# Linear attention's first layer norm: variance as token columns, root and reciprocal on four columns, spread by a product with ones

## What was changed

The squares become the stationary operand and one column of `ones` the moving one, so that each group of 128 tokens gives its variances as one column with tokens on the partitions: eight products with one column each in place of two with 512. Root and reciprocal work on 128x4. VectorE then multiplies the identity with each of the four columns into four diagonal matrices side by side (128x512), and a product of `ones` with these puts the reciprocal of each token on all partitions in PSUM. The factor 1/256 of `ones` in this product is made up for in the scale of the root. The spread stands behind query 5 in TensorE's program, and the product that gives y reads it from PSUM. The identity is a sixth load of 64 KB before the first pass.

```diff
+class TurnedNorm:
...
+        self.std, self.rstd, self.diag = sb("std", [P, BLK // P]), sb("rstd", [P, BLK // P]), sb("diag", [P, BLK // P, P])
...
+    def tensor_var(self, pe, n, psum):
+        pe.wait_ge(self.square_ready, n + 1 + START)
+        for g in range(BLK // P):
+            for k in range(KD):
+                mm = self.nc.tensor.matmul(psum[:, g:g + 1], self.square[:, k, P * g:P * g + P], self.ones[:, 0:1], start=(k == 0), stop=(k == KD - 1))
+        mm.then_inc(self.var_ready, 1)
+
+    def tensor_spread(self, pe, n, psum):
+        pe.wait_ge(self.diag_ready, n + 1 + START)
+        self.nc.tensor.matmul(psum, self.ones[:], self.diag[:].rearrange("p g t -> p (g t)"), start=True, stop=True).then_inc(self.spread_ready, 1)
...
+    def scalar_std(self, act, n, psum):
+        act.wait_ge(self.var_ready, n + 1 + START)
+        act.wait_ge(self.rstd_ready, n + START)
+        self.nc.scalar.activation(self.std[:], psum[:, 0:BLK // P], ACT.Sqrt, bias=self.eps[:], scale=1.0 / (D * D)).then_inc(self.std_ready, 1)
...
+    def vector_diag(self, dve, n):
+        dve.wait_ge(self.std_ready, n + 1 + START)
+        self.nc.vector.reciprocal(self.rstd[:], self.std[:]).then_inc(self.rstd_ready, 1)
+        dve.wait_ge(self.rstd_ready, n + 1 + START)
+        shape = [P, BLK // P, P]
+        self.nc.vector.tensor_tensor(self.diag[:], self.ident[:].unsqueeze(1).broadcast_to(shape), self.rstd[:].unsqueeze(2).broadcast_to(shape),
+                                     ALU.mult).then_inc(self.diag_ready, 1)
+
+    def vector_out(self, dve, n, out, psum):
+        dve.wait_ge(self.spread_ready, n + 1 + START)
+        self.nc.vector.tensor_tensor(out, self.centre[:], psum.unsqueeze(1).broadcast_to([P, KD, BLK]), ALU.mult).then_inc(self.done, 1)
...
-        norm, tail = Norm(nc, ctx, "l0_norm", ones), Norm(nc, ctx, "l0_tail", ones)
+        ident = sb("l0_ident", [P, P])
+        norm, tail = TurnedNorm(nc, ctx, "l0_norm", ones, ident), Norm(nc, ctx, "l0_tail", ones)
...
-                            norm.tensor_var(pe, n, var_ps[:])
+                            norm.tensor_var(pe, n, var_ps)
                             if n < last_n:
                                 query(n + 1, 5, bank[3])
+                            norm.tensor_spread(pe, n, var_ps[:])
+                            if n < last_n:
                                 query(n + 1, 6, bank[6])
                                 query(n + 1, 7, bank[7])
...
+                            norm.vector_diag(dve, n)
                             dve.wait_ge(t_ready, 2 * n - 1 + START if n > first_n else START)
-                            norm.vector_out(dve, n, norm.centre, y[:])
+                            norm.vector_out(dve, n, y[:], var_ps[:])
```

More of the change, by code:

```diff
@@ L160, in vector, with __init__, sb, tensor_mean @@
         self.vector_out(dve, n, z, out)
+class TurnedNorm:
+    def __init__(self, nc, ctx, name, ones, ident):
+        self.nc, self.ones, self.ident = nc, ones, ident
+        sem = lambda s: ctx.semaphore(f"{name}_{s}")
+        self.mean_ready, self.centre_ready, self.square_ready, self.var_ready = (sem(s) for s in ("mean_ready", "centre_ready", "square_ready", "var_ready"))
+        self.std_ready, self.rstd_ready, self.diag_ready = sem("std_ready"), sem("rstd_ready"), sem("diag_ready")
+        self.spread_ready, self.done = sem("spread_ready"), sem("done")
+        def sb(part, shape):
+            return ctx.enter_context(nc.sbuf_tensor(f"{name}_{part}", shape, F32))
+        self.square, self.centre = sb("square", [P, KD, BLK]), sb("centre", [P, KD, BLK])
+        self.std, self.rstd, self.diag = sb("std", [P, BLK // P]), sb("rstd", [P, BLK // P]), sb("diag", [P, BLK // P, P])
+        self.eps = sb("eps", [P, 1])
+    def tensor_mean(self, pe, z, z_ready, z_value, mean_psum):
+        pe.wait_ge(z_ready, z_value + START)
+        for k in range(KD):
+            mm = self.nc.tensor.matmul(mean_psum, self.ones[:], z[:, k], start=(k == 0), stop=(k == KD - 1))
+        mm.then_inc(self.mean_ready, 1)
+    def tensor_var(self, pe, n, psum):
+        pe.wait_ge(self.square_ready, n + 1 + START)
+        for g in range(BLK // P):
+            for k in range(KD):
+                mm = self.nc.tensor.matmul(psum[:, g:g + 1], self.square[:, k, P * g:P * g + P], self.ones[:, 0:1], start=(k == 0), stop=(k == KD - 1))
[3 more added lines that the diff above has]
+        self.nc.tensor.matmul(psum, self.ones[:], self.diag[:].rearrange("p g t -> p (g t)"), start=True, stop=True).then_inc(self.spread_ready, 1)
+    def scalar_square(self, act, n):
+        act.wait_ge(self.centre_ready, n + 1 + START)
+        self.nc.scalar.activation(self.square[:], self.centre[:], ACT.Square).then_inc(self.square_ready, 1)
+    def scalar_std(self, act, n, psum):
+        act.wait_ge(self.var_ready, n + 1 + START)
+        act.wait_ge(self.rstd_ready, n + START)
+        self.nc.scalar.activation(self.std[:], psum[:, 0:BLK // P], ACT.Sqrt, bias=self.eps[:], scale=1.0 / (D * D)).then_inc(self.std_ready, 1)
+    def vector_centre(self, dve, n, z, mean_psum):
+        dve.wait_ge(self.mean_ready, n + 1 + START)
+        self.nc.vector.tensor_tensor(self.centre[:], z[:], mean_psum.unsqueeze(1).broadcast_to([P, KD, BLK]),
+                                     ALU.subtract).then_inc(self.centre_ready, 1)
+    def vector_diag(self, dve, n):
[8 more added lines that the diff above has]
+        self.nc.vector.tensor_tensor(out, self.centre[:], psum.unsqueeze(1).broadcast_to([P, KD, BLK]), ALU.mult).then_inc(self.done, 1)
@@ L227, in _ @@
                         if b == 0:
-                            for dst, name in ((wk, "wk"), (wv, "wv"), (bk, "bk"), (bv, "bv"), (gather, "d_gather")):
+                            for dst, name in ((wk, "wk"), (wv, "wv"), (bk, "bk"), (bv, "bv"), (gather, "d_gather"), (ident, "ident")):
                                 sp.dma_start(dst[:], io[name]).then_inc(first_in, 16)
@@ L244, in _ @@
                             nc.gpsimd.memset(x[:, :, :, 0:PAD], 0.0).then_inc(x_padded, 1)
-                            nc.gpsimd.memset(norm.eps[:], 1e-5).then_inc(cleared, 1)
+                            nc.gpsimd.memset(norm.eps[:], 1e-5 / (D * D)).then_inc(cleared, 1)
                             nc.gpsimd.memset(tail.eps[:], 1e-5).then_inc(cleared, 1)
@@ L254, in _ @@
                         if b == 0:
-                            act.wait_ge(first_in, 16 * 5 + START)
+                            act.wait_ge(first_in, 16 * 6 + START)
                             for dst, name in ((cols, "l0_cols"), (pick, "l0_pick"), (wq, "wq"), (wo, "wo"), (w1, "w1"), (w2, "w2")):
@@ L267, in _ @@
                         if b == 0:
-                            dve.wait_ge(first_in, 16 * 5 + START)
+                            dve.wait_ge(first_in, 16 * 6 + START)
                             dve.wait_ge(cleared, 6 + START)
@@ L293, in _ @@
                         if b == 0:
-                            pe.wait_ge(first_in, 16 * 5 + START)
+                            pe.wait_ge(first_in, 16 * 6 + START)
                             pe.wait_ge(cleared, 6 + START)
@@ L479, in one_block @@
                             nc.scalar.preload_act_table(ACT.Sqrt)
-                            norm.scalar_std(act, n, var_ps[:])
+                            norm.scalar_std(act, n, var_ps)
                             if n < last_n:
```

## The program it belongs to

```python
B, S, D, H, DH, FF = 2, 2048, 256, 16, 64, 1024
def _layer_norm(x, g, b):
    m = jnp.mean(x, axis=-1, keepdims=True)
    v = jnp.mean(jnp.square(x - m), axis=-1, keepdims=True)
    return (x - m) * jax.lax.rsqrt(v + 1e-05) * g + b
Q = jax.nn.elu(q) + 1.0
K = jax.nn.elu(k) + 1.0
KV = jnp.einsum('bshd,bshm->bhdm', K, v)
Z = 1.0 / (jnp.einsum('bshd,bhd->bsh', Q, K.sum(axis=1)) + EPS)
o = jnp.einsum('bshd,bhdm,bsh->bshm', Q, KV, Z).reshape(b, s, H * DH)
attn_out = o @ Wo + bo
x = _layer_norm(src + attn_out, g1, be1)          # the norm that is changed
y = jax.nn.gelu(x @ W1 + b1, approximate=False) @ W2 + b2
return _layer_norm(x + y, g2, be2)
```

## Where the time went without the edit

| | |
|---|---|
| median of the runs | 4448.15 us |
| the profiled execution: its time, its span | 4443.86 us, 4442.0 us |
| PE (TensorE) busy, share of the span | 3924.3 us, 88% |
| DVE (VectorE) busy | 2307.5 us, 52% |
| ACT (ScalarE) busy | 1933.2 us, 44% |
| mean granted TensorE clock | 0.96 of full speed |
| PE stop ahead of L427, last block of the second batch | 6.53 us |
| DVE reciprocal of 128x8 elsewhere (L1625) | 198 ns |
| DVE reciprocal of l_norm_rstd (L150), 8 times | 3353 ns each |

### Its profile

The page is one execution under the profiler, slowest core; times in us unless marked ns, Lnnn a source line. Parts: engine busy times, 40 slices in busy tenths (PEclk is TensorE's granted clock), DMA queues, the critical chain, the costliest instruction groups (busy, mean ns, idle before and its releaser), DMA issues. The chain is left out here.

```text
span 4442.0 us, 148097 instructions
## 1 busy us (share of the span) xinstructions
PE 3924.3 (88%) x66004; PEld 2652.0 (60%) x66005; DVE 2307.5 (52%) x3463; ACT 1933.2 (44%) x2831; POOL 1450.9 (33%) x1335
## 2 busy tenths in 40 slices
PE   8999798986898864999999999899999999889988
PEld 4433243334345534888788788788787888734433
DVE  4434453443311143766666766666666766624338
ACT  2333223332111113666666666566565666622224
POOL 0000000000400023666666666566565666500001
PEclk9999899996899986999999999999999999989999
DMA  3000000004101122000000000000000000010001
GB/s 124 5 0 0 4 15 0 1 0 179 40 11 37 38 76 78 10 9 11 11 8 11 11 7 11 10 9 11 11 8 11 11 7 11 10 66 28 19 0 38
DMA packets 76179, 105.32 MB, mean 24 GB/s; under 512 B 7408, under 2 KB 58416, under 8 KB 73264
## 3 DMA queue, kind: packets, MB, share of 16 engines
q1 hardware_dynamic: 65328, 73.54, 4.8%
q10 hardware_dynamic: 7168, 14.17, 0.8%
q0 software_dynamic: 3072, 8.39, 0.6%
HBM read 68.16 MB, written 27.92 MB: 22 GB/s over the span
## 5 line engine op out<-in xcount | busy, mean ns | idle before, releaser
L661 POOL MEMSET c_zeros<- 128x256 f32 x1 | 0.3, 311 | 1052.1 <-POOLq L51 1052.1
L1552 DVE TENSOR_TENSOR d_rhs_lv<-d_qk,d_ex 128x256 f32<-128x256 f32 x386 | 262.8, 733 | 0.0
L2145 PE MATMUL f_bank<-f_y,f_w 128*128 128x512 f32 x512 | 225.8, 597 | 15.4 <-DVE f_y L2190 15.4
L1207 POOL TENSOR_TENSOR d_lhs_diag<-d_kb,d_ex 128x512 f32<-128x512 f32 x65 | 147.4, 2268 | 118.8 <-ACT d_exs L1344 114.3
L2145 PEld LDWEIGHTS f_bank<-f_y,f_w 128*128 128x128 f32 x512 | 97.3, 191 | 142.2 <-issue 125.9
L1581 DVE COPY_PREDICATED d_UQ<-d_level_masks,d_Z 128x256 f32<-128x256 uint32 x256 | 99.2, 439 | 151.6 <-issue 115.5
L1224 POOL TENSOR_TENSOR d_MMi<-d_MM,d_masks 128x512 f32<-128x512 f32 x64 | 81.8, 1278 | 244.6 <-ACT d_MM L1348 244.6
L1810 PE MATMUL d_f<-d_wv,d_h 128*64 128x512 f32 x512 | 130.0, 605 | 30.4 <-DVE d_qk L1539 30.2
L1211 POOL TENSOR_TENSOR d_lhs_lv<-d_kb,d_ex 128x256 f32<-128x256 f32 x193 | 151.1, 796 | 0.0
L1241 POOL TENSOR_TENSOR d_kqG<-d_qk,d_exs 128x1024 f32<-128x1024 f32 x64 | 150.8, 2357 | 0.0
L912 DVE TENSOR_TENSOR c_r_hid<-c_r_sl,c_bank 128x512 f32<-128x512 f32 x40 | 27.5, 687 | 234.5 <-PE c_bank L835 127.0
(11 more groups left out here) (373 smaller groups left out, 10536.8 us busy)
## 6 DMA issues: line engine op xcount, KB each, us to landing
sorted_in<-c_zeros SPq DMA_DIRECT2D x1, 5248.0 KB, 27.0
c_r_in<-sorted_in SPq DMA_DIRECT2D x40, 128.0 KB, 2.0
sorted_out<-c_r_y ACTq DMA_DIRECT2D x40, 128.0 KB, 1.7
c_gate<-in_expert_gate SPq DMA_DIRECT2D x9, 512.0 KB, 13.8
c_up<-in_expert_up SPq DMA_DIRECT2D x9, 512.0 KB, 14.6
c_down<-in_expert_down SPq DMA_DIRECT2D x9, 512.0 KB, 14.9
d_xb<-x SPq DMA_DIRECT2D x34, 128.0 KB, 2.7
d_x_res<-x SPq DMA_DIRECT2D x33, 128.0 KB, 2.5
```

Of the source, the lines that this page charges most:

```text
L1207: nc.gpsimd.tensor_tensor(lhs_diag[:], kb2[p][:, c], ex[:, 4], ALU.mult)
L1552: last = nc.vector.tensor_tensor(rhs_lv[:, l, :, j].rearrange("p h (m t) -> p h m t", t=half), blocks(qk2[p][:, c, :, j], half)[:, :, :, 1 ...
L2145: mm = nc.tensor.matmul(dst[m % 2][:], w[:, k, P * m:P * m + P], y2[:, k], start=(k == 0), stop=(k == KD - 1))
```

## On the chip

The edit hardly moved the run time (-0.2%).

The changed kernel takes 4439.82 us (median of 19 runs, 4430.13 to 4449.12) against 4448.66 us for the kernel before (median of 19, 4440.45 to 4458.59): ratio 0.998, 95% interval 0.9972 to 0.9988, 8.8 us less. The profiled execution took 4440.68 us, against 4443.86 us before.

A forecast was written before the change was run, and what follows sets the result against it. TensorE was taken to set the pace, stopping for y; 6 us from six middle blocks and 2 us from two last ones, less 0.5 us for the sixth load, gave 7.5 us less: 4440.5 us, range 4432 to 4448.

The forecast's parts named there:

- The likeliest outcome: Whole kernel: time within 0.2% of the kernel before, chance 0.54; faster by over 0.2% had 0.38, slower 0.08.
- TensorE sets the pace, and stops 2.24 us in a middle block for y: Ahead of the first feed-forward product, TensorE waits 2.24 us in a middle block because y is not ready.
- Root, reciprocal and diagonal take 0.2, 0.2 and 0.65 us: After the variance: root on 4 columns 0.2 us, reciprocal 0.2, diagonal 0.65, ready near 380.2.
- 1.0 us less in each of six middle blocks: Middle blocks: feed-forward starts at 384.5 instead of 385.44, 1.0 us less in each of six, 6 us.
- Sixteen short products at an estimated 0.12 us each, 1.95 us: New variance on TensorE: sixteen one-column records bound by weight loads, 0.12 us each at full clock, 1.95 us together.
- The strongest way to the slower side: Short products take 0.25 us and hold the clock down: 1.4 us net per block, near 4459 us; slower by over 0.2%: 0.08.
- 1 us less in each of the two last blocks: Last blocks of a batch, where the chain itself counts: about 1 us less each, 2 us together.
- 0.5 us for the sixth load: At the kernel's start: the sixth load may add 0.5 us.

## Looking back

### Why the prediction was right

The forecast was 4440.5 us, with 7.5 us of gain; measured were 4439.82 us and 8.8 us of gain (ratio 0.998, interval 0.9972 to 0.9988). The likeliest outcome was said to be a change of less than 0.2%; the measured one lies on that line. The main cause of the gain is that the reciprocal over 512 columns, 3.35 us, left the chain from the variance to y, for a reciprocal of 0.18 us, a diagonal of 0.69 us and a spread. With that long reciprocal alone put back behind the spread, the kernel took 4466.37 us against 4445.13 us of the kernel before on the same chip; with it alone taken out of the kernel before, 4412.07 us. In what follows a block's length runs from the start of z, the sum that goes into the norm, to the start of the next denominators. A middle block is one of the six in which TensorE has queries of the next block to do.

- **TensorE sets the pace, and stops 2.24 us in a middle block for y.** This held. Without the long reciprocal and without extra work the feed-forward started 6.87 us behind the variance, TensorE's work without a gap, instead of 9.28 us. By the block's length the stop was worth 2.52 us, somewhat more than the idle time that its row shows.
- **Root, reciprocal and diagonal take 0.2, 0.2 and 0.65 us.** They took 0.26, 0.18 and 0.69 us. The spread began 1.26 us behind the root's start, which is what the prediction had.
- **1.0 us less in each of six middle blocks.** Measured 0.95 us, the same in all six once the clock is set aside: y 1.69 us sooner, 0.74 us of it lost because TensorE is still at its queries. Of the 2.52 us that the long reciprocal alone is worth in such a block, 1.57 us go to the spread.
- **Sixteen short products at an estimated 0.12 us each, 1.95 us.** The term was 0.24 us too large: they took 1.71 us, 0.107 us each, and cost no more than the four long records. The estimate halved 0.245 us, a quarter of a row in which four of the router's loads take 0.98 us at a granted clock of 0.50. But that row runs to the end of the last load, which lasts 0.33 us, and overlaps what follows; from start to start these loads are 0.214 us apart. The short products of the changed kernel, and their loads, start 0.112 us apart at full clock. The Trainium skill, page "TensorE: Matmul & The Clock Gate", section "LDWEIGHTS (loading the stationary operand)", puts the nanoseconds of a load at its columns divided by 1.2, which gives an estimate of 107 ns for 128 columns. At full clock the trace agrees within 5%, with 0.107 us per record over the sixteen; at the lower clock the router's 0.214 us are twice that. The 0.24 us changed nothing in the sum, since TensorE then waits for the diagonal: with two short products instead of eight, a middle block was no shorter (8.43 us from variance to feed-forward both times), as the root waits for its table load.
- **The strongest way to the slower side: the short products run at 0.25 us and hold the clock down.** It did not happen: in the changed kernel the granted clock is 1.00 from 376 to 386 us, around a feed-forward's start, and no middle block lost time to the clock from y to the denominators. Its price was not worked out either: 3 us more on TensorE less a stop of 2.24 us is 0.8 us in a block, and the forecast put 1.4 us, without a row for the rest.
- **1 us less in each of the two last blocks.** 1.23 us (from z to y, the normed block, 14.5 to 13.27 us). The spread's row there is 2.07 us, where 1.9 us were put. How much of the 1.23 us is the chain's is not separated: with the kernel before and only its middle blocks' stops filled, the same stretch fell to 13.4 us as the clock stayed up longer.
- **0.5 us for the sixth load.** The first product started at 13.88 us instead of 13.48 us, released by the identity: 0.4 us. Of these 0.2 us are left at the first denominators.
- **What the sum left out: the clock.** In the kernel before, the 2.24 us stop is at times followed by some 3 us at the lower clock, worth 1.7 us. Over one trace of each kernel, the kernels with this stop (the kernel before, the same with the denominators' stop filled, and the changed one with the long reciprocal put back) show it in 7 of 18 middle blocks; the five kernels without it or with it filled, in none of 30. Filling the stop with unused products, so that y came no sooner, brought 6.6 us (interval 3 to 12). The changed kernel won 3.4 us in this way in two middle blocks, and 1.3 us from the denominators to z of the two last blocks, where the granted clock was 0.93 instead of 0.86. In the same trace it lost 2.9 us from the denominators to z in two middle blocks, 1.1 us in the second pass over keys and values (clock 0.97 instead of 0.98), and 0.9 us behind the last blocks' y (0.80 and 0.81 instead of 0.85 and 0.86). In that pair of traces all this comes to 0.1 us lost, and the rest, 5.7 us of middle blocks and 2.5 us of last ones less 0.2 us at the start, is the 7.9 us at the end of attention.

So the steps of the sum held in size, and that the total was close is in part luck: effects of the clock that the sum did not hold, several microseconds each way, offset one another in the trace. How they balance on average is open, and with it how much of the median's 8.8 us is the chain's: the lengths of the blocks give it some 8 us, but a filled stop without any shorter chain also brought 6.6 us. One trace of each kernel says little on it, and the stages behind attention, whose code is the same in all kernels here, took between 2853 and 2866 us (from the router's first copy to the first scaled block of the last feed-forward) in eight traces. That spread of 13 us is more than the whole effect, and only the many runs and the lengths measured inside the stage bring it out.

### What to carry to other kernels

When a slow elementwise step works on values that are equal on all partitions, turning them so that tokens lie on the partitions makes it nearly free (3.35 to 0.18 us), but the way back is a product on the engine that may set the pace: here 1.57 of 2.52 us went to it. Measure the stop that the chain causes on that engine, and expect little more than it (2.52 us where the row showed 2.24); then subtract the new work and its waits. When the pacing engine is TensorE, count with a stop also what the clock does behind it.

### What the runs showed of the hardware

- One-column float32 products came as fast as their weight loads: both started 0.112 us apart at full clock, and sixteen records took 1.71 us, where the router's eight-column ones started 0.214 us apart at a granted clock of 0.50.
- A row that merges several loads runs to the end of the last one: four loads read as 0.98 us, of which the last one's own time is 0.33 us, while one starts every 0.214 us. A price per load is read from start to start.
- The reciprocal took 3.35 us on 128x512 and 0.18 us on 128x4; read from PSUM it was no slower (3.36 us).
- A stop of 2.24 us (2.38 us with the long reciprocal put back) was followed by the lower clock in some middle blocks and not in others of the same kernel, at the same place in the program, at 1.6 to 1.7 us each time; the six stops of 0.53 us, where it was filled, were not. With the stop filled by unused products, the kernel before became 6.6 us faster, although TensorE did 24 records more, 10 us of work at 0.43 us each.
